# Score products over all 128 rows, first-pass tables per head, and the causal mask moved off the matrix engine

**Profiler page.** One profiled execution on the slowest core, in us unless ns is written; L12 is line 12 of the kernel. 1 busy time (PEld: TensorE's weight loads), 2 busy tenths in 40 slices (PEclk: granted clock), 3 DMA queues, 4 the chain that ended last, 5 costly groups with the idle time before them and its releaser, 6 DMA issues. The chain is left out here.

```text
span 6177.3 us, 63775 instructions
## 1 busy us (share of the span) xinstructions
PE 4972.6 (80%) x20685; PEld 1592.7 (26%) x20733; DVE 3017.8 (49%) x7956; ACT 2185.4 (35%) x4554; POOL 1386.6 (22%) x1061
## 2 busy tenths in 40 slices
PE   0599989999677777777777787777778899999995
PEld 0122323333122111122122122222222333333332
DVE  3344344444554555545555556666666453433430
ACT  0133434334243333333333344443333334344342
POOL 0000222223212100021012022223232324133145
PEclk9655657556576555667667678787888778687687
DMA  6211121121311211121111112222222111111111
GB/s 171 90 31 40 35 57 45 37 67 44 80 53 43 84 42 36 51 55 53 55 48 53 52 41 60 68 60 75 67 68 63 40 54 50 57 44 37 34 36 47
DMA packets 205175, 342.96 MB, mean 56 GB/s; under 512 B 37238, under 2 KB 108422, under 8 KB 204828
## 3 DMA queue, kind: packets, MB, share of 16 engines
q1 hardware_dynamic: 195040, 306.91, 18.0%
q10 hardware_dynamic: 9804, 31.98, 1.8%
HBM read 284.44 MB, written 85.65 MB: 60 GB/s over the span
## 5 line engine op out<-in xcount | busy, mean ns | idle before, releaser
L1395 ACT ACTIVATE Ex<-bank 128x512 f32<-128x512 f32 (+3 forms) x3328 | 1617.6, 525 | 2269.3 <-PE bank L762 1087.3
L1430 DVE CUSTOM_DVE_ANT_0 waste<-bank,tab_m 128x512 bf16<-128x512 f32 (+3 forms) x1792 | 1083.5, 629 | 983.8 <-PE bank L707 980.5
L746 PE MATMUL bank<-QA,KA 64*128 64x512 bf16 (+4 forms) x2816 | 1069.8, 420 | 368.8 <-ACT Ex L1395 361.8
L1421 DVE TENSOR_REDUCE mx<-bank 128x1 f32<-128x512 f32 (+3 forms) x1536 | 818.5, 554 | 1065.6 <-PE bank L710 740.8
L707 PE MATMUL bank<-KA,QA 63*128 63x512 bf16 (+3 forms) x3328 | 1192.8, 438 | 81.1 <-DVE mx L1430 26.1
L729 PE MATMUL bank<-Ex,V_sb 128*9 128x512 f32 (+3 forms) x6656 | 1092.9, 741 | 0.1
L1774 POOL TENSOR_SCALAR common<-common 128x512 f32<-128x512 f32 x272 | 404.8, 1488 | 1989.0 <-ACT common L1362 1366.9
L1682 DVE TENSOR_TENSOR bank<-bank,tab_e 128x512 f32<-128x512 f32 (+1 forms) x1088 | 662.3, 623 | 176.2 <-PE bank L746 122.5
L746 PEld LDWEIGHTS bank<-QA,KA 64*128 64x128 bf16 (+1 forms) x2816 | 254.8, 98 | 1161.8 <-ACT Ex L1395 713.1
L707 PEld LDWEIGHTS bank<-KA,QA 63*128 63x128 bf16 x3328 | 266.4, 98 | 1020.3 <-issue 473.6
L762 PE MATMUL bank<-QA,pick 64*128 64x512 bf16 x512 | 265.2, 518 | 195.1 <-DVE bank L1682 194.5
(11 more groups left out here) (145 smaller groups left out, 2970.1 us busy)
## 6 DMA issues: line engine op xcount, KB each, us to landing
common<-wt_d SPq DMA_DIRECT2D x272, 256.0 KB, 3.3
q_d<-split SPq DMA_DIRECT2D x192, 96.0 KB, 1.9
k_d<-split SPq DMA_DIRECT2D x192, 96.0 KB, 1.9
tab_e<-decay_t SPq DMA_DIRECT2D x32, 512.0 KB, 5.8
tab_m<-decayb_t SPq DMA_DIRECT2D x32, 480.0 KB, 5.5
QA<-q_d SPq DMA_DIRECT2D x128, 96.0 KB
KA<-k_d SPq DMA_DIRECT2D x128, 96.0 KB
KF<-k_d SPq DMA_DIRECT2D x192, 64.0 KB, 3.3
```

The costliest lines, as they stand in the source:

```text
L746: ins = nc.tensor.matmul(dst, KA[n % 3][rows, hd % 2, j * P:(j + 1) * P], QA[n % 3][rows, hd % 2, I * CH + q0:(I + 1) * CH], start=True, s ...
L1395: nc.scalar.activation(Ex[:, (U0[n] + u) % 2, hd, 0:CH - q0], score_bank(n, u, x)[:, 0:CH - q0], ACT.Exp).then_inc(exped.sem, 1)
L1421: nc.vector.tensor_reduce(mx[:, hd, i, m:m + 1], src, AX.X, ALU.max).then_inc(m_taken.sem, 1)
L1430: nc.vector.tensor_tensor_reduce(out=waste[:, s % 2, 0:width], in0=src, in1=tab_m[:, e % 2, c0:c0 + width], scale=1.0, scalar=NEG * 1e8, o ...
```

**Old kernel.**

- time, median of 2 (lowest, highest): 6168.26 us (6148.47, 6188.04)
- profiled execution: time, span: 6179.08 us, 6177.3 us
- mean granted TensorE clock: 0.713
- busy: PE, DVE, ACT, POOL: 4972.6 us (80%), 3017.8 (49%), 2185.4 (35%), 1386.6 (22%)
- PE weight loads: 1592.7 us (26%), beside the matmuls
- triangle matmuls, first pass (L710) and second pass (L749): x1024, 265.9 us, and x1024, 266.6 us

**Task.**

```
x = x + causal_attention(layernorm(x));  x = x + moe0(layernorm(x))
x = x + decay_attention(layernorm(x));   x = x + moe0(layernorm(x))    # scores * decay_mask[head]
x = x + sparse_attention(layernorm(x));  x = x + moe1(layernorm(x))    # q.k + pos_bias, offsets {0..64, 96, 128, 192}
x = x + rope_causal_attention(layernorm(x)); x = x + moe1(layernorm(x))

# a causal attention
scores = einsum('bhqd,bhkd->bhqk', q, k) / sqrt(8)
scores = where(tril, scores, -inf)
out    = einsum('bhqk,bhkd->bhqd', softmax(scores), v)
```

**Change tried.** In the tile of keys each head has a plane of its own, in which only its rows are filled and the other head's rows hold zeros; the products of the first and second pass then contract over 126 or 128 rows of both heads' queries, and none of them is confined to half the rows. The maximum's rows move to 126 and 127. The triangle matmuls go: in the first pass DVE adds a mask in the instruction that takes the maximum, and in the second pass GpSimd sets to zero the exponentials above the diagonal, four heads in one instruction, for which the products with the values wait. The tables of the first pass (decay, sparse) become six places used head by head, loaded in two portions for an epoch, and the first pass of these attentions goes head by head.

```diff
 FAR_TERMS = 6
 FAR_ROWS = FAR_TERMS * 2 * HD
 
-MAX_ROW = HALF - 1
+MAX_ROW = P - 2
+
+TABLES = 6
 NFAR = PARTS + FAR_TERMS
 
 
 HEADS = (0, 2, 1, 3)
-FIRST_HEADS = (2, 0, 3, 1)
 
 
...
         self.chunk_end = [u == self.U - 1 or self.units[u + 1][0] != self.units[u][0] for u in range(self.U)]
         self.diagonal = [] if not self.causal else [u for u, (I, j, q0) in enumerate(self.units) if j >= TPC * I]
-        self.parts = [(h, i, m, min(CH, (T if self.full else P * (i + 1)) - CH * m))
-                      for i in range(TPB) for m in range(T // CH) if self.full or P * (i + 1) > CH * m for h in FIRST_HEADS]
+        if self.causal:
+            self.parts = [(h, i, m, min(CH, P * (i + 1) - CH * m))
+                          for i in range(TPB) for m in range(T // CH) if P * (i + 1) > CH * m for h in HEADS]
+        else:
+            self.parts = [(h, i, m, min(CH, (T if self.full else P * (i + 1)) - CH * m))
+                          for h in range(GH) for i in range(TPB) for m in range(T // CH) if self.full or P * (i + 1) > CH * m]
         self.NP = len(self.parts)
         self.UM = self.U - (2 if self.full else 3)
...
             with ExitStack() as mem:
                 QA = [sb(f"QA{i}", [P, 2, T], bf16, where=mem) for i in range(3)]
-                KA = [sb(f"KA{i}", [P, 2, T], bf16, where=mem) for i in range(3)]
+                KA = [sb(f"KA{i}", [P, GH, T], bf16, where=mem) for i in range(3)]
                 QF = [sb(f"QF{i}", [FAR_ROWS + 1, GH, CH], bf16, where=mem) for i in range(2)]
...
                 nrow = sb("nrow", [GH * TPB, P], bf16, where=mem)
                 waste = sb("waste", [P, 2, CH], bf16, where=mem)
-                tab_m = sb("tab_m", [P, 2, GH * TABX], bf16, where=mem)
+                tab_m = sb("tab_m", [P, TABLES * TABX], bf16, where=mem)
                 tab_e = sb("tab_e", [P, GH, T], where=mem)
-                tab_p = tab_m[:, 1, GH * T:(GH + PARTS) * T].rearrange("p (r t) -> p r t", t=T)
-                tri = sb("tri", [P, P], bf16, where=mem)
+                tab_p = tab_m[:, TABLES * T:(TABLES + PARTS) * T].rearrange("p (r t) -> p r t", t=T)
+                upto = sb("upto", [P, CH], bf16, where=mem)
+                tri = upto[:, CH - P:CH]
                 ident_b = sb("ident_b", [P, P], bf16, where=mem)
-                pick = sb("pick", [P, P], bf16, where=mem)
+                pick = sb("pick", [P, 2, P], bf16, where=mem)
 
...
                 def lowest(n, u, hd):
                     return L0[n] + PLAN[n].near.index((u, hd)) + 1
 
-                def rows_of(hd, rows=HALF):
-                    return slice(HALF * (hd // 2), HALF * (hd // 2) + rows)
+                def table_of(e, hd):
+
+                    full = PLAN[epochs[e][0]].full
+                    g = GH * (e if full else e - SPARSE0) + hd
+                    return int(not full), g % TABLES, g // TABLES
 
                 def v_slot(b, k):
...
                             hd, i, m, width = p.parts[s]
                             pe.wait_ge(*ring_free())
                             dst = ring_tile(("max", n, s), m_taken(M0[n] + s + 1), taken_time(n, s))
-                            rows = rows_of(hd, MAX_ROW)
-                            ins = nc.tensor.matmul(dst[:, 0:width], QA[n % 3][rows, hd % 2, i * P:(i + 1) * P],
-                                                   KA[n % 3][rows, hd % 2, m * CH:m * CH + width], start=True, stop=True)
-                            if p.causal and P * (i + 1) <= CH * (m + 1):
-                                ins = nc.tensor.matmul(dst[:, width - P:width], ident_b[:], tri[:], start=False, stop=True,
-                                                       skip_group_check=True)
-                            ins.then_inc(m_scores.sem, 1)
+                            nc.tensor.matmul(dst[:, 0:width], QA[n % 3][0:MAX_ROW, hd % 2, i * P:(i + 1) * P],
+                                             KA[n % 3][0:MAX_ROW, hd, m * CH:m * CH + width], start=True,
+                                             stop=True).then_inc(m_scores.sem, 1)
 
                     def turn_maxima(n):
...
                         I, j, q0 = p.units[u]
                         pe.wait_ge(*exped(S0[n] + (u + 1) * GH))
+                        if u in p.diagonal:
+                            pe.wait_ge(*masked(D0[n] + p.diagonal.index(u) + 1))
                         first = u == 0 or p.chunk_end[u - 1]
                         if first:
...
                             ins = nc.tensor.matmul(dst, KF[I][:, hd, j % TPC * P:(j % TPC + 1) * P], QF[I][:, hd, :],
                                                    start=True, stop=True)
                         else:
-                            rows = rows_of(hd, MAX_ROW + (not p.full))
-                            ins = nc.tensor.matmul(dst, KA[n % 3][rows, hd % 2, j * P:(j + 1) * P],
+                            rows = slice(0, MAX_ROW if p.full else P)
+                            ins = nc.tensor.matmul(dst, KA[n % 3][rows, hd, j * P:(j + 1) * P],
                                                    QA[n % 3][rows, hd % 2, I * CH + q0:(I + 1) * CH], start=True, stop=not by_pe)
-                        if u in p.diagonal:
-                            ins = nc.tensor.matmul(dst[:, 0:P], tri[:], ident_b[:], start=False, stop=True, skip_group_check=True)
                         if by_pe:
                             pe.wait_ge(*tabp((epoch_of[n] - SPARSE0 + 1) * 16))
...
                         I, j, q0 = PLAN[n].units[u]
                         hd = HEADS[x]
                         pe.wait_ge(*biased(changed(n, u, hd)))
-                        nc.tensor.matmul(score_bank(n, u, x), pick[rows_of(hd), :],
-                                         QA[n % 3][rows_of(hd), hd % 2, I * CH:(I + 1) * CH],
+                        nc.tensor.matmul(score_bank(n, u, x), pick[:, hd // 2, :],
+                                         QA[n % 3][:, hd % 2, I * CH:(I + 1) * CH],
                                          start=False, stop=True, skip_group_check=True).then_inc(lowered.sem, 1)
 
...
                                 sp.dma_start(QA[i][row:row + m * HD, :, :],
                                              at(q3_d, base + part * (LN_D * T) + s * (2 * T),
                                                 [[0, m], [GH * T, HD], [1, 2 * T]])).then_inc(ready[i].sem, 16)
-                                sp.dma_start(KA[i][row:row + m * HD, :, :],
+                                sp.dma_start(KA[i][row:row + m * HD, 2 * s:2 * s + 2, :],
                                              at(k3_d, base + s * (2 * T), [[GH * T, m * HD], [1, 2 * T]])).then_inc(ready[i].sem, 16)
                                 row += m * HD
...
                                                 [[GH * T, 2 * HD], [T, GH], [1, CH]])).then_inc(far_ready[I].sem, 16)
                             row += rows
 
-                    def load_tab_m(e):
+                    def load_tab_m(e, heads):
                         n, l, g = epochs[e]
                         full = PLAN[n].full
                         width = TABX if full else T
-                        if e >= 2:
-                            sp.wait_ge(*m_taken(M0[n - 2]))
-                        for hd in range(GH):
-                            sp.dma_start(tab_m[:, e % 2, hd * width:(hd + 1) * width],
+                        if e == SPARSE0:
+                            sp.wait_ge(*m_taken(M0[n]))
+                        for hd in heads:
+                            kind, i, turn = table_of(e, hd)
+                            if turn > 0:
+                                before_e, before_hd = divmod(GH * (e - SPARSE0 * kind) + hd - TABLES, GH)
+                                last = epochs[before_e + SPARSE0 * kind][0] + 1
+                                sp.wait_ge(*m_taken(M0[last] + (before_hd + 1) * (PLAN[last].NP // GH)))
+                            sp.dma_start(tab_m[:, i * width:(i + 1) * width],
                                          at(decayb_t if full else biasr_t, (g * GH + hd) * (P * width),
-                                            [[width, P], [1, width]])).then_inc(tabm[e % 2].sem, 16)
+                                            [[width, P], [1, width]])).then_inc(tabm[kind][i].sem, 16)
 
                     def load_tab_e(e):
...
                     def store_row(n):
                         sp.wait_ge(*n_copied(n + 1))
                         for s in range(2):
-                            sp.dma_start(QA[n % 3][HALF * s + MAX_ROW:HALF * s + MAX_ROW + 1, :, :],
+                            sp.dma_start(QA[n % 3][MAX_ROW + s:MAX_ROW + s + 1, :, :],
                                          nrow[2 * TPB * s:2 * TPB * (s + 1), :]).then_inc(n_stored.sem, 16)
                         if PLAN[n].full:
...
                                     load_far(n, 1)
                                     store_far_row(n, 1)
                                 for e in range(len(epochs)):
```

(42 more changed lines are left out.)

**Estimate beforehand.** It took TensorE's order of work to bound the causal stretches; triangles (390 us) and switches (200 us) make some 590 us, of which about 320 us come off 6168.26 us, giving 5850 us, range 5600 to 6120.

**Outcome.** New time over old: 0.8265, so faster.

The kernel after takes 5098.24 us (median of two runs, 5094.91 to 5101.56), against 6168.26 us before: a ratio of 0.8265, 95% interval 0.8149 to 0.8382. That is far outside the 5600 to 6120 us of the prediction, on the fast side.

A forecast was written before the change was run, and what follows sets the result against it.

The forecast's parts named there:

- TensorE's order of work bounds the causal stretches: Two causal stretches, together about 2,870 us: TensorE's order of work sets their time; in one it is busy 366 of 400 us.
- A triangle costs about 0.19 us, 390 us in all: Causal stretches: each of the 2,048 triangle matmuls taken out costs an estimated 0.19 us, so about 390 us go.
- A switch between a product of half the rows and one of all costs 0.1 us: Causal stretches: TensorE loses about 0.1 us where half-row and all-row products meet; for 2,048 scores about 200 us more go.
- The switches saved and the side-by-side products lost cancel in the decay and sparse stretches: Mainly decay and sparse stretches: losing side-by-side 512-column products (0.23 us for both) costs as much as the saved switches give.
- The clock may fall once the engine idles: TensorE: its clock may fall once it idles, one of three things that take the rest of some 590 us.
- DVE's masked maximum costs what the plain one did: First pass, on DVE: the maximum with the mask costs the same as the plain maximum, so nothing is added.
- A mask of GpSimd costs 1.27 us, mostly hidden: Second pass, on GpSimd: 256 masks of 128x512, each near 1.27 us, 325 us in all, most of it hidden.
- Some 590 us are taken from TensorE, and a bit over half of it, 320 us, reaches the end: Whole kernel: of some 590 us taken from TensorE, a bit over half, about 320 us, shortens the kernel in the end.

**Why the prediction was wrong: it counted on no gain from TensorE's clock.**

The main cause of the 1,070 us is the clock that the chip grants TensorE, which rose because the score products go over all rows. Busy time times granted clock, which is the work counted in microseconds at full clock, fell by only 305 us (3,475 to 3,170 over the four attentions); by this measure the rest came from the clock. With each score product confined to 64 of the 128 rows, the granted clock was 0.71 of full; with the same products over all rows, the other head's rows multiplied by zeros, it is 0.89. In the changed kernel, putting only the products back on half the rows brought the clock back to 0.74 and the time to 5,765 us, from 5,098. Putting only the triangle matmuls back left the time at 5,095 us. With both put back it took 6,245 us, in one run. So with the tables per head in place the rows alone give the whole gain (6,245 to 5,095 us). The whole-row products without these tables were not run.

Point by point:

- **TensorE's order of work bounds the causal stretches.** Right: 1270 of 1406 us busy in the first.
- **A triangle costs about 0.19 us, 390 us in all.** Right in the main for the kernel before. With products on half the rows, taking the triangles away saved 480 us (6,245, one run, to 5,765), over the 390; the prediction had put some 200 us more on the switches that go with them. But in the kernel as changed they are worth nothing measurable (5,095 with them, 5,098 without). In the first stretch busy time times clock gives the price: (1231 x 0.63 - 869 x 0.71) / 1,024 triangles = 0.15 us each on half rows, and (779 x 0.89 - 752 x 0.86) / 1,024 = 0.05 us on whole rows; and there TensorE, busy 75% of the stretch, has room for them. The two parts of the change remove the same loss, so their gains don't add.
- **A switch between a product of half the rows and one of all costs 0.1 us.** Right. Measured alone, 256 columns on half and 128 on all rows took 0.547 us a pair at 1.2 GHz; the same columns all on 128 rows took 0.320 at that clock.
- **The switches saved and the side-by-side products lost cancel in the decay and sparse stretches.** Right as a sum, and the wrong conclusion. Busy time times clock of the decay stretch is 1,017 us before and 1,043 after. In the sparse stretch it is 782 and 766. The prediction went on to give these stretches no gain. They gave 338 and 81 us, because the clock rose from 0.66 to 0.89 and from 0.81 to 0.91.
- **The clock may fall once the engine idles.** This is the step that failed: the clock stood in the sum only as a possible loss. TensorE is less busy (70% against 80%) and the clock went up, from 0.71 to 0.89. What decided was over how many rows the products ran. Alone, 180 back-to-back products of 512 columns on rows 0 to 63 took 77 us, all at 1.2 GHz; on 128 rows with zeros in half they took 41 us, nearly all at 2.4 GHz. Inside the kernel with every product on half the rows, widening the second pass of the causal and sparse attentions and the lowering products of the decay attention raised the clock of the first stretch from 0.71 to 0.80 and took 245 us off (5,765 to 5,521; 0.935 and 0.897 of the kernel before), although TensorE's busy time times clock in the first stretch rose from 617 to 669 us with the added switches. A sign stood in the profile before: the first causal stretch had TensorE busy 90% of the time at a clock of 0.61, the sparse one 79% at 0.81. A clock that is lowest where the engine is busiest is hard to square with one that follows busy time alone; it is a hint and no proof, as a low clock also makes the same work look busier.
- **DVE's masked maximum costs what the plain one did.** Right: DVE is busy 611 us in the first stretch before and 609 after.
- **A mask of GpSimd costs 1.27 us, mostly hidden.** Half the size, and hidden: 0.67 us each, 172 us in all, and the instructions that depend on it waited 3.8 us in the whole kernel.
- **Some 590 us are taken from TensorE, and a bit over half of it, 320 us, reaches the end.** Both too low: TensorE's busy time fell by 1,413 us, and 1,078 us, 76% of that, came off the span. The missing part is the clock and not the work: at the clock of before, 0.71, the 305 us at full clock are about 430 us, an estimate, and so not more than the 590.

The Trainium skill, "TensorE: Matmul & The Clock Gate", section "Part 1: The HAM clock gate (the 'warmup' mystery)", says that the throttled clock is the default and that sustained activity releases it. On whole rows this case agrees: products of 512 columns came 0.427 us apart at first and 0.216 us apart after the ninth. On one half of the rows the engine was busy without a gap for 77 us and the clock was not released; there the measurement decides.

Between half rows and whole rows in the changed kernel lie 667 us. Busy time times clock is 1,057 us on half rows and 1,043 on all in the decay stretch, and differs by less than 5% in each of the others, so by this measure nearly all of it goes with the clock. Still open is what share of the rise the switches have. Half rows without any switch stayed at 1.2 GHz for 77 us, so the rows are enough; but products alternating between half and all rows stayed there too, for 82 us, and no run in the kernel held either of the two still.

**What to carry to other kernels.**

If a kernel keeps TensorE busy and the granted clock still stands near 0.6, look at how many rows its products use before cutting work. Products on one half of the rows can be slower than the same products padded with zero weights to all rows, which cost no more columns: here 0.428 against 0.226 us for 512 columns. Two halves in turn do as well only where the clock stays up: back to back they reached 2.4 GHz, at a pace of 0.79 us for two they didn't. And before adding up two gains, ask whether they remove the same loss: the triangles were worth 480 us on half rows and nothing measurable on whole rows.

**What the runs showed of the hardware.**

- Products on rows 0 to 63 alone kept TensorE at 1.2 GHz through 77 us without a gap; products on rows 0 to 63 and 64 to 127 in turn, back to back, got the full clock and ran side by side (180 in 25.2 us), but at a pace of 0.79 us for two each lasted 0.60 us, as at 1.2 GHz, through 37 us; 128 rows with zero weights in half did as well as 128 rows of data (40.7 and 41.6 us).
- Going from a product on half the rows to one on all and back costs about 0.23 us for both ways, seen at 1.2 GHz (0.547 us for 256 and 128 columns, against 0.320 where both go over all rows); a stretch that alternated so stayed at 1.2 GHz for 82 us.
- The granted clock of the records can be wrong: 100 products came 0.428 us apart, which is 1.2 GHz for 512 columns, while it read 1.00. It read 1.00 through the first 185 us of that run, also where TensorE idled (a later idle stretch reads 0.51). In the attention kernels it reads 1.00 up to 200 us as well, which lifts their means (0.713 and 0.894) a little. The Trainium skill, "TensorE: Matmul & The Clock Gate", section "Seeing it yourself", warns that such records have been seen to be unreliable on trn2; this run agrees, for its first 185 us.
